# Reordering the opening rows and re-placing the second-norm steps in an attention and feed-forward kernel

**Profiler page.** One profiled execution on the slowest core, in us unless ns is written; L12 is line 12 of the kernel. 1 busy time (PEld: TensorE's weight loads), 2 busy tenths in 40 slices (PEclk: granted clock), 3 DMA queues, 4 the chain that ended last, 5 costly groups with the idle time before them and its releaser, 6 DMA issues.

```text
span 1623.7 us, 20461 instructions; the slowest of 8 cores (1619.0 to 1623.7 us)
## 1 busy us (share of the span) xinstructions
PE 1583.5 (98%) x8232; PEld 763.4 (47%) x8395; DVE 321.1 (20%) x610; ACT 304.3 (19%) x388; POOL 203.9 (13%) x424
## 2 busy tenths in 40 slices
PE   4999999999999999999999999999999999999998
PEld 3555556444444444444444444444444444444443
DVE  4355465382110000000000000000000200201102
ACT  5677657221110000000000000000000100100200
POOL 4232243111110000000000000000010000000000
PEclk9999999999999999999999999999999999999999
DMA  8974665465442222222222222221252522523411
GB/s 179 175 144 93 143 170 157 157 232 198 145 151 78 78 78 78 78 78 78 78 78 78 78 78 75 70 73 70 90 181 78 182 78 78 177 72 99 159 52 53
DMA packets 52083, 181.44 MB, mean 112 GB/s; under 512 B 5904, under 2 KB 6416, under 8 KB 48656
## 3 DMA queue, kind: packets, MB, share of 16 engines
q0 software_dynamic: 38592, 135.94, 28.3%
q1 hardware_dynamic: 8640, 35.72, 6.1%
q10 hardware_dynamic: 4752, 8.40, 1.9%
HBM read 126.17 MB, written 16.78 MB: 88 GB/s over the span
## 4 chain that ended last, share of the span: by engine, by line
PE 96%; DMA 2%; issue 1%; DVE 0%; POOL 0%; ACT 0%; SPq 0%; DVEq 0%; POOLq 0%; ACTq 0%
PE PS L892 54%; PE PS L1032 27%; PE PS L549 6%; PE PS L630 3%; PE PS L586 3%; DMA arena<-winT 1%; DMA arena<-x 1%; PE PS L351 1%; PE PS L518 0%; PE PS L511 0%; POOL arena L342 0%; PE PS L570 0%; POOL arena L94 0%; ACT arena L592 0%; DVE arena L366 0%
## 5 line engine op out<-in xcount | busy, mean ns | idle before, releaser
L892 PE MATMUL PS<-arena 128*128 128x512 bf16 x4013 | 880.4, 379 | 4.4
L892 PEld LDWEIGHTS PS<-arena 128*128 128x128 bf16 x4096 | 400.4, 98 | 481.6
L1032 PE MATMUL PS<-arena 128*128 128x512 bf16 x2007 | 440.0, 379 | 2.2
L1032 PEld LDWEIGHTS PS<-arena 128*128 128x128 bf16 x2048 | 200.4, 98 | 241.6
L912 DVE SCALAR_TENSOR_TENSOR arena<-PS,cols_s,arena 128x1024 bf16<-128x1024 f32 (+1 forms) x78 | 85.1, 1092 | 741.8 <-PE PS L892 730.1
L909 ACT ACTIVATE arena<-PS,cols_s 128x1024 bf16<-128x1024 f32 (+1 forms) x78 | 75.0, 961 | 784.4 <-PE PS L892 764.8
L94 POOL DMA_DIRECT2D arena<-wg x78 | 41.4, 531 | 793.1 <-PE PS L892 723.5
L592 ACT ACTIVATE arena<-PS 128x1024 bf16<-128x1024 f32 x128 | 128.0, 1022 | 48.2 <-PE PS L586 47.9
L549 PE MATMUL PS<-arena 128*128 128x512 bf16 x490 | 117.4, 380 | 2.5 <-DMA arena<-winT 2.0
L1018 DVE TENSOR_TENSOR arena<-PS,arena 128x512 f32<-128x512 f32 (+1 forms) x33 | 22.3, 674 | 392.3 <-PE PS L1032 392.3
L1009 ACT ACTIVATE arena<-arena,c_s 128x512 f32<-128x512 f32 x32 | 25.5, 811 | 322.9 <-DVE arena L1021 308.0
(11 more groups left out here) (89 smaller groups left out, 386.8 us busy)
## 6 DMA issues: line engine op xcount, KB each, us to landing
arena<-wg POOLq DMA_DIRECT2D x78, 512.0 KB, 3.5
arena<-wu POOLq DMA_DIRECT2D x78, 512.0 KB, 4.3
arena<-wd POOLq DMA_DIRECT2D x64, 512.0 KB, 3.6
arena<-x SPq DMA_DIRECT2D x16, 1024.0 KB, 7.4
arena<-winT POOLq DMA_DIRECT2D x31, 512.0 KB, 7.1
x1sp<-arena SPq DMA_DIRECT2D x8, 1024.0 KB, 4.7
arena<-x1sp ACTq DMA_DIRECT2D x32, 256.0 KB, 6.1
out<-arena SPq DMA_DIRECT2D x31, 256.0 KB, 5.1
```

The lines of the kernel that those rows point to most:

```text
L892: f = lambda En, n=n, hf=hf, hc=hc, b0=b0, w=w: En.matmul(bank(b0 + n), w[:, hc * 128:(hc + 1) * 128], x1T[hf][:, hc, :], start=(hc == 0), ...
L1032: return lambda En: En.matmul(bank(j), fuse[:, ic, j * 128:(j + 1) * 128], wdb[(q * 16 + g) % 8][:, c * 512:(c + 1) * 512], start=(ic == 0 ...
```

**Old kernel.**

| what | value |
|---|---|
| median of 3 runs | 1626.28 us |
| the profiled execution's own time | 1625.37 us |
| its span, slowest core (cores: 1619.0 to 1623.7) | 1623.7 us |
| TensorE matmul busy | 1583.5 us (98%) |
| VectorE, ScalarE, GpSimd busy | 321.1, 304.3, 203.9 us |
| gate and up matmuls (L892), busy | 880.4 us |
| down matmuls (L1032), busy | 440.0 us |
| projection (L549), scores (L586), values (L630), busy | 117.4, 69.6, 80.8 us |

**Reference program.**

```python
# attention block on n1 = layernorm(x)
normed_q = rms_norm(n1, norm_query_w)
proj = normed_q @ W_in.T                      # 2048 -> 16 heads x 128
q = proj.reshape(B, S, H, D) @ W_q.T
k = stored_patterns @ W_k.T                   # 16 heads x 1024 patterns x 128
v = stored_patterns @ W_v.T
probs = softmax(einsum('bshd,hmd->bhsm', q * sigmoid(beta), k))
attn = einsum('bhsm,hmd->bshd', probs, v)
x1 = x + rms_norm(attn, norm_retrieved_w) + n1
# feed-forward block on n2 = layernorm(x1), int8 weights with scales
gate = silu((n2 @ w_gate) * s_gate)           # 2048 -> 8192
up = (n2 @ w_up) * s_up
out = x1 + ((gate * up) @ w_down) * s_down
```

**Change tried.** In the opening, the root of the third tile (number 2) goes ahead of the second tile's evictions; before, it stood in the middle of them. The wait of GpSimd for the third x tile goes. The loads of patterns and W_in are issued for number 1 right after the norm of tile 1, and for numbers 2 and 3 together after the norm of tile 3; before, number 1 came after the norm of tile 2, number 2 after that of tile 3, and number 3 at the end of `first_rows`. In the second norm of the first half, the shift and the norm (`x1n`) of a tile have places of their own, the transpositions follow the norm as before by 2 and 4 positions, and the sums of squares of tiles 4 to 7 move.

```diff
--- before.py
+++ after.py
@@ -409,7 +409,6 @@
                 root(0)
                 inverse(0)
                 apply(0)
-                pool.wait(t_x[2])
                 load_pat(0)
                 load_w(0)
                 t_s[1] = ln_in(1)
@@ -422,20 +421,22 @@
                 ln_in(2, 0, 1)
                 inverse(1)
                 apply(1)
+                load_pat(1)
+                load_w(1)
                 t_s[2] = ln_in(2, 1, 4)
-                nqT_part(1, 0, 8, 2, act, lambda: root(2))
+                root(2)
+                nqT_part(1, 0, 8, 2, act)
                 ln_in(3, 0, 1)
                 inverse(2)
                 apply(2)
-                load_pat(1)
-                load_w(1)
                 t_s[3] = ln_in(3, 1, 4)
                 nqT_part(1, 8, 8, 3, act, last_roots)
                 turn(6)
                 inverse(3)
                 apply(3)
-                load_pat(2)
-                load_w(2)
+                for n in (2, 3):
+                    load_pat(n)
+                    load_w(n)
                 nqT_part(2, 0, 8, 0)
                 nqT_part(2, 8, 8, 1, act)
                 turn(2)
@@ -449,8 +450,6 @@
                 proj_tiles(3, 4)
                 kv(0, 2, dve, 7)
                 kv(0, 3, act, 4)
-                load_pat(3)
-                load_w(3)
 
             t_r0 = [None]
 
@@ -767,17 +766,17 @@
 
                 shifts = {}
                 if hf == 0:
-                    for j, p0, p1 in zip(js, (6, 17, 28, 39), (20, 28, 40, 51)):
+                    for j, p0, p1, p2 in zip(js, (6, 17, 28, 39), (17, 29, 40, 51), (20, 31, 43, 52)):
                         for c in range(8):
                             at(p0 - 1 + c, lambda j=j, c=c: weighted(j, c))
                             at(p0 + c, lambda j=j, c=c: summed_w(j, c))
                         for c in range(4):
                             at(p0 + 2 * c + 2, lambda j=j, c=c: stats(j, c))
                         at(p0 + 9, lambda j=j: shifts.update({j: root(j, 1)}))
-                        at(p0 + 11, lambda j=j: shifts[j]())
-                        at(p1, lambda j=j: x1n(j))
-                        x1T_of(j, (p1 + 2, p1 + 4))
-                    for j, p0 in ((4, 35), (5, 36), (6, 47), (7, 48)):
+                        at(p1, lambda j=j: shifts[j]())
+                        at(p2, lambda j=j: x1n(j))
+                        x1T_of(j, (p2 + 2, p2 + 4))
+                    for j, p0 in ((5, 36), (4, 39), (7, 40), (6, 48)):
                         at(p0, lambda j=j: squares(j, 1, 8, 16, t_A[1]))
                 else:
                     for i, j in enumerate(js):
```

**After the run.** About level: a run takes 0.37% less time than it did.

The kernel takes 1620.21 us (median of 8 executions; 1625.84 us before, also 8). The ratio of the times is 0.9963, with a 95% interval of 0.9952 to 0.9974: faster by 5.6 us in the medians and 6.0 by the ratio, where 4.1 had been forecast.

The account below looks back on a forecast made before the run. TensorE was taken to bound the kernel, so only its idle time could be regained: 1.0, 2.0 and 1.7 sum to 4.7 us, of which 4.1 was kept. Forecast 1622.2 us, between 1619.8 and 1625.2.

Parts of the forecast that it names:

- 1.0 in the opening: Third tile's root ahead of the second's evictions: its norm starts some 1.2 us earlier, bounded by ScalarE's idle 0.40 and 0.77.
- 2.0 in TensorE's waits for W_in: Opening loads asked for in pairs: second W_in tile some 5 us sooner, fourth ahead of fifth; both waits go, 2.0 us.
- 1.7 in the second norm: A transposition waited 1.7 us for ScalarE's normalisation; new places give the shift three quarters after its root: 1.7 us gained.
- less 0.6: Some of the 4.7 us returns as waits elsewhere, ScalarE being nearly full in the first slot; 4.1 us kept.
- the change can only take back idle time of TensorE: Whole kernel: TensorE busy 1583.5 of 1623.7 us, its work unchanged; gains only from idle in the opening and attention-slot stalls.
- The way to a slower kernel: Opening: earlier patterns and W_in share transfers with third and fourth x tiles, late by 5 us; about 1627.5 us; slower 0.06.

**Why the prediction was right, and where it was off.**

It was forecast that the kernel would gain 4.1 us: 1.0 in the opening, 2.0 in TensorE's waits for W_in and 1.7 in the second norm, less 0.6. It gained 5.6 (ratio 0.9963, 0.9952 to 0.9974; 6.0 us by the ratio). All three places gained, so the mechanisms were right in kind; the sizes were not. With the second norm's places alone changed the gain was 3.7 us by the ratio, where 1.7 was counted, and with the opening alone changed, its loads included, 2.1, where 3.0 was counted. That the sum came out as near as it did is in part luck, since the errors have opposite signs.

**The main cause is the place of tile 1 in the second norm.** With the second norm's places alone changed the kernel took 1621.7 us (ratio 0.9977, or 3.7 us), and with tile 1's alone 1621.7 as well (0.9984, 0.9972 to 0.9995, or 2.6 us); with the opening alone changed it took 1622.7 (0.9987, or 2.1 us). In the mean over the cores of all executions the same three took 2.9, 2.6 and 1.7 us off a core, and the whole change 4.4. The chain in the kernel before (start us, us):

```profile
226.38 0.18 POOL L282 TENSOR_TENSOR npa_s<-r_s 128x1 f32<-128x1 f32 x1 [1.97 <-DVE rs_s L641]
...
230.19 0.19 POOL L285 TENSOR_TENSOR r_s<-npa_s,r_s 128x1 f32<-128x1 f32 x1 [0.20 <-POOL npa_s L284]
...
230.49 0.53 DVE L751 SCALAR_TENSOR_TENSOR n_s<-mv_s,r_s 128x1 f32<-128x1 f32 x1 [3.62 <-POOL r_s L285]
...
231.16 2.09 ACT L758 ACTIVATE arena<-arena,n_s,r_s 128x2048 bf16<-128x2048 f32 x1 [4.01 <-DVE n_s L751]
...
233.40 0.61 PE L351 MATMUL PS<-mats_s,arena 128*128 128x128 bf16 x8 [1.65 <-ACT arena L758]
```

GpSimd's twelve steps for the root take 4.0 us (226.38 to 230.38). The shift and the norm stood two short quarters behind it, VectorE idled 3.62 us and ScalarE 4.01 us for it, and TensorE stopped for 1.65 us. In the kernel after:

```profile
223.95 0.18 POOL L282 TENSOR_TENSOR npa_s<-r_s 128x1 f32<-128x1 f32 x1 [1.97 <-DVE rs_s L640]
...
227.74 0.19 POOL L285 TENSOR_TENSOR r_s<-npa_s,r_s 128x1 f32<-128x1 f32 x1 [0.20 <-POOL npa_s L284]
...
230.59 0.15 DVE L750 SCALAR_TENSOR_TENSOR n_s<-mv_s,r_s 128x1 f32<-128x1 f32 x1
...
230.89 2.09 ACT L757 ACTIVATE arena<-arena,n_s,r_s 128x2048 bf16<-128x2048 f32 x1
...
235.58 0.61 PE L351 MATMUL PS<-mats_s,arena 128*128 128x128 bf16 x8
```

The root takes as long as before, but is done 2.7 us before the shift comes up, and nobody waits. The prediction had this right.

**The step that failed: the stall was priced at its own length.** The prediction held that the change can only take back idle time of TensorE, and so counted this stall at the 1.7 us of waiting that the profile showed. Two things came on top.

The first is the clock. All eight cores waited 1.6 to 1.7 us, and on three of them TensorE's granted clock fell to 0.50 behind the wait. There TensorE is busy and still loses 1.6 to 1.7 us: from the end of the wait to the first gate matmul these three took 52.8 to 52.9 us, the others 51.2. Nine matmuls that nobody reads, put into the wait, kept the wait and removed the fall: with the opening changed, first scores to first gate matmul took 249.3 to 249.6 us on all eight cores, and 251.0 to 251.2 on five of the eight without the filling. Over all traces the clock fell there on 8 of 24 cores with the wait standing and on none of 16 with it filled. The filling took 0.6 us off the mean core (2.24 us below the kernel before, against 1.65 without it). In the time of the slowest core the price is less sure: the profiled executions differ by 1.6 us, the ratios by 0.3 us only.

The Trainium skill, page "TensorE: Matmul & The Clock Gate", in its Part 1, says that the clock is gated by how busy the engine has recently been, and names the levels of 1.2 and 2.4 GHz. The trace agrees: 0.50 and 1.00, and the fall behind idle time.

The second is smaller. On core 1, whose clock stayed up, first scores to first gate matmul fell from 249.5 to 247.2 us, 0.7 more than the wait. Waits of scores and values for ScalarE, 0.6 us in sum before and 0.4 after, are 0.2 of it; the other 0.4 to 0.5 us is not idle time of TensorE in the trace, and its cause stays open. An estimate from these rows, 2.3 us on every core and 1.65 on a third of them, gives 2.85 us a core; measured were 2.91. That the slowest core gained more, 3.7 us, would follow if a loss that strikes some of the cores weighs more there; this is argued, not measured.

**W_in: right in kind, too large for the kernel.** The prediction counted the 2.0 us that TensorE waited for W_in, and the waits were gone as forecast. On core 0, counted from the first moments, the second tile of W_in was asked for 5.0 us sooner and the fourth 6.1 us sooner, ahead of the fifth. With the loads moved no core of four traces (32 cores) waits for W_in; with the loads of before 15 of 32 cores do, for 0.5 to 2.8 us. But only core 0 had 2.0 us of it in the profile; core 3 had 0.6, core 7 0.5 and the other five none. The 2.0 us came from the page of one core. With the loads alone moved the ratio was 0.9991 (0.9980 to 1.0001), 1.5 us that the interval does not hold apart from nothing; the mean core gained 0.8 us.

**The opening's ScalarE: 1.0 us counted, 0.9 found in the median core.** The prediction bounded the gain of the earlier root by ScalarE's idle time of 0.40 and 0.77 us. First moments to first scores fell from 24.64 to 23.77 us, and the bound held. What it missed is a tail: see the last part.

**"Some of it returns as waits elsewhere, since ScalarE is nearly full": wrong in place.** No new wait stands in the first slots, and the 0.6 us taken off for it made the forecast smaller. The one new wait, of 1.2 and 1.3 us, stands in the gate and up part, at 368 us, on cores 0 and 5, the two slowest of the profile after. The trace shows it ending 0.25 us behind the landing of a tile of gate weights, so it is not a wait for ScalarE. Such waits stand on single cores of other variants too, with the opening alone, tile 1 alone or the loads alone changed (up to 2.6 us), so it is not shown to come from the change.

**The way to a slower kernel did not come.** The prediction's rival was that patterns and W_in, asked for earlier, would delay the x tiles by 5 us. The fourth x tile was late for VectorE by 0.39 us on core 0, and the kernel was faster.

**What to carry to other kernels.**

Price a stall of TensorE by what follows it as well: look at the granted clock behind it on every core, and at the waits of every core, since the slowest core of one trace is not the slowest of the next. A shift or a norm that comes up in an engine's list before its root is finished stops that engine and all that hangs on it; its place has to be reckoned from the duration of the steps before (here 4.0 us) against the length of the quarters between. The buffer that is read first has to be asked for first: on core 0 of the kernel before, the loads that GpSimd asked for landed in the order of asking, the fifth tile of W_in (asked for at 32.34 us) at 42.94 us and the fourth, which was needed first and asked for at 33.90, at 50.98.

**What the runs showed of the hardware that was not expected.**

The clock falls after quite a short stop, and not every time. With the wait of 1.6 us for the norm standing it fell on 3 of 8 cores of the kernel before, on 5 of 8 with the opening alone changed and on none of 8 with the loads alone: 8 of 24. With the wait gone or filled it fell there on none of 40. It also fell on one core behind a wait of 2.6 us for gate weights, and on one behind a wait of 2.8 us for W_in, but not on a core that waited 1.4 us for gate weights. What decides between the cores is not known.

The clock also rises at different times in the opening. Seven of the 40 cores whose third root stood inside the evictions took 25.9 to 27.0 us from first moments to first scores, and in all seven the transpositions still ran at the lower clock at 24 to 25 us (two more took 25.3 and 25.7 us with the clock up by then); of the 24 cores with the root first the longest took 24.7. Core 5 of the kernel before, and core 5 of the kernel after (the clock column of the windows reads 1.00 there in both; the durations tell the level):

```profile
23.62 1.01 PE L351 MATMUL PS<-mats_s,arena 128*128 128x128 bf16 x8 [0.50 <-POOL arena L342]
24.80 1.01 PE L351 MATMUL PS<-mats_s,arena 128*128 128x128 bf16 x8 [0.17 <-POOL arena L342]
...
27.10 2.43 PE L570 MATMUL PS<-arena 128*128 128x256 bf16 x16
```

```profile
23.25 0.61 PE L351 MATMUL PS<-mats_s,arena 128*128 128x128 bf16 x8
24.22 0.61 PE L351 MATMUL PS<-mats_s,arena 128*128 128x128 bf16 x8 [0.37 <-POOL arena L342]
...
25.42 1.91 PE L569 MATMUL PS<-arena 128*128 128x256 bf16 x16
```

Eight transpositions take 1.01 us in the first and 0.61 in the second, the sixteen first projections 2.43 and 1.91. With the root first the gap ahead of the third tile's transpositions, 0.48 to 0.91 us on the 40 cores, is gone on 14 of the 24 and 0.35 us at most on the others. That the gap is what delays the rise was not tried by itself; it fits that the loads alone, with the root left where it was, still had two such cores.
